# A token tower's opening: the embedding projected without its norm, dummy products first, late tiles' sums moved to VectorE and GpSimd

**Profiler page.** One profiled execution on the slowest core, in us unless ns is written; L12 is line 12 of the kernel. 1 busy time (PEld: TensorE's weight loads), 2 busy tenths in 40 slices (PEclk: granted clock), 3 DMA queues, 4 the chain that ended last, 5 costly groups with the idle time before them and its releaser, 6 DMA issues.

```text
span 172.2 us, 3898 instructions; the slowest of 8 cores (170.6 to 172.2 us)
## 1 busy us (share of the span) xinstructions
PE 148.9 (86%) x1556; PEld 79.1 (46%) x1556; DVE 102.4 (59%) x338; ACT 123.9 (72%) x161; POOL 39.2 (23%) x61
## 2 busy tenths in 40 slices
PE   0199898898899999999999999999998899988441
PEld 0099574463344544334445564434532253558320
DVE  4118979972153897872424447822485996536892
ACT  2210237699885799999998699898989999940290
POOL 4874002026800000458693000040002000000200
PEclk9999999999999999999999999999999999999975
DMA  3888859200000000000000000000000000000022
GB/s 43 166 154 119 117 110 184 66 0 4 0 0 4 2 0 4 2 4 2 4 0 0 4 0 4 0 4 0 0 4 0 0 6 0 0 4 0 0 91 91
DMA packets 3721, 5.13 MB, mean 30 GB/s; under 512 B 1100, under 2 KB 2968, under 8 KB 3704
## 3 DMA queue, kind: packets, MB, share of 16 engines
q1 hardware_dynamic: 3152, 4.09, 10.7%
q0 software_dynamic: 384, 0.79, 4.3%
q10 hardware_dynamic: 168, 0.01, 0.1%
HBM read 4.10 MB, written 0.79 MB: 28 GB/s over the span
## 4 chain that ended last, share of the span: by engine, by line
PE 63%; DVE 13%; ACT 12%; issue 3%; DMA 3%; POOL 3%; ACTq 1%; DVEq 0%
PE ps_o L1139 23%; PE ps_s L1108 13%; ACT probs L647 5%; ACT gelu L657 4%; DMA gelu<-in_L_tok_segm_table 3%; PE ps_j L1183 3%; PE ps_s L1077 3%; PE ps_j L1252 3%; PE ps_j L1210 2%; PE ps_j L1185 2%; PE ps_j L1287 2%; PE ps_s L1046 2%; PE ps_j L1222 1%; DVE kT L855 1%; DVE vq L815 1%
## 5 line engine op out<-in xcount | busy, mean ns | idle before, releaser
L647 ACT ACTIVATE probs<-ps_s 128x1024 f32<-128x1024 f32 x96 | 92.3, 1026 | 9.2 <-PE ps_s L1108 8.5
L1139 PE MATMUL ps_o<-probs,v_sb 128*32 128x256 f32 x768 | 53.4, 386 | 1.0 <-DVE qk_n L834 0.8
L1108 PE MATMUL ps_s<-qT,kT 64*128 64x256 f16 (+1 forms) x320 | 34.4, 295 | 1.5 <-ACT probs L647 1.1
L1139 PEld LDWEIGHTS ps_o<-probs,v_sb 128*32 128x32 f32 x768 | 19.0, 109 | 20.5 <-issue 10.5
L1108 PEld LDWEIGHTS ps_s<-qT,kT 64*128 64x128 f16 x320 | 11.3, 94 | 26.2 <-ACT probs L647 12.5
L574 POOL TENSOR_TENSOR h_all<-h_all,b_row 128x384 f32<-128x384 f32 (+1 forms) x3 | 4.1, 1353 | 66.4 <-DVE xq L944 66.4
L554 POOL TENSOR_TENSOR stack<-qk_n,stack 128x384 f16<-128x384 f32 x6 | 5.5, 925 | 44.5 <-DVE stack L843 25.9
L953 DVE TENSOR_SCALAR gelu<-gelu,ia,qlo 128x256 f32<-128x256 f32 (+1 forms) x18 | 7.6, 452 | 1.8 <-ACT gelu L657 1.8
L521 POOL DMA_INDIRECT o_nat<-in_L_tok_token_table,idx x8 | 7.8, 972 | 3.2 <-issue 1.9
L1210 PE MATMUL ps_j<-ident_h,stack 128*128 128x128 f16 x96 | 7.6, 220 | 0.7 <-DVE stack L849 0.3
L657 ACT ACTIVATE gelu<-ps_j,b_sb,s_sb 128x256 f32<-128x256 f32 (+1 forms) x14 | 8.0, 675 | 0.1
(11 more groups left out here) (189 smaller groups left out, 217.6 us busy)
## 6 DMA issues: line engine op xcount, KB each, us to landing
w_nat<-in_L_ffn_w SPq DMA_DIRECT2D x2, 576.0 KB, 12.3
h_all<-in_positions SPq DMA_DIRECT2D x2, 192.0 KB, 5.1
hn<-in_positions SPq DMA_DIRECT2D x1, 384.0 KB, 4.7
gelu<-in_L_ffn_alpha_a SPq DMA_DIRECT2D x1, 384.0 KB, 6.9
out<-h_all SPq DMA_DIRECT2D x1, 384.0 KB, 2.4
out<-h_all SPq DMA_DIRECT2D x2, 192.0 KB, 1.9
wqk_nat<-in_L_attn_qkv_weight SPq DMA_DIRECT2D x1, 288.0 KB, 5.9
wp<-in_proj_weight_t SPq DMA_DIRECT2D x1, 144.0 KB, 12.7
```

The source lines that it names most:

```text
L647: nc.scalar.activation(probs[:, u % PROBS, 2 * pair:2 * pair + 2], ps_s[:, 2 * pair:2 * pair + 2], ACT.Exp, scale=SCORE_SCALE).then_inc(ex ...
L1108: last = mm(to, kT[rows, head // 2, m * P:(m + 1) * P], qT[rows, head // 2, first:first + width], start=True, stop=True)
L1139: last = mm(ps_o[32 * j:32 * (j + 1), columns], v_sb[:, m, (GH * group + j) * VE:(GH * group + j) * VE + 2 * D], src, start=(n == 0 and ha ...
```

**Old kernel.**

| what | value |
|---|---|
| time, median of 3 runs | 175.05 us (174.86 to 175.2) |
| the profiled execution's own time | 174.01 us |
| its span, slowest core (all: 170.6 to 172.2 us) | 172.2 us |
| mean granted TensorE clock of the cores | 0.974 to 0.986 |
| busy: TensorE products, ScalarE, VectorE, GpSimd | 86%, 72%, 59%, 23% |
| the chain that ended last, by engine | TensorE 63%, VectorE 13%, ScalarE 12%, DMA 3%, GpSimd 3% |

**Reference program.**

```python
h = segm_table[segment_label] + positions + token_table[input_tensor]   # 1024 x 192 per core
def _layernorm(x, eps=1e-5):
    return (x - mean(x)) / sqrt(var(x) + eps)
def attention(x):                       # 12 heads of 16
    q, k, v = split(x @ qkv_weight.T)   # 192 -> 3 x 192
    q = layer_norm_of_each_head(q) * 16 ** -0.5    # the same norm, eps 1e-5, over 16
    k = layer_norm_of_each_head(k)
    return softmax(q @ k.T) @ v @ proj_weight.T
h = h + attention(_layernorm(h))
h = h + quantised_ffn(_layernorm(h))    # 192 -> 768, GELU, -> 192
```

**Patch.** The tiles are transposed and projected as embedded, with neither mean nor root taken off first. To stand for the mean, the rows of the weights lose their own mean over the 192 inputs: `M0` on VectorE for queries and keys, `M1` with the sums on VectorE, the subtraction on GpSimd and a transpose on TensorE (`U`) for values, which replaces the transposed copy that the host had passed in. The root's factor drops out of the head norm but for its epsilon, which becomes a share of each token's variance (`share`); the values are multiplied by the root when they are copied out (`C`). The roots of all tiles are now computed by GpSimd. A pair of tiles is turned in four transposes with overlapping columns and not three. For the late tiles GpSimd adds the positions to the token rows (`J`), TensorE places the segments only, and VectorE sums (`T2`, `T3`). Ten dummy products (five `d`) stand at the head of the list, and the list of the opening is put in another order.

```diff
@@ -96,56 +96,56 @@
 START = """
-e0 i p0 e1 K0 T0 p1 d d t0 t1 P02 z0 d d d N0 d N1 T1 t2 d d K1 t3 A0 P22 N2 N3 q0 r0 B0 r1 S02 p2 q1 A2 n0 u0 n1
-d w0 v0 p3 v1 B2 u1 w1 k0 q2 D0 z1 k1 r2 D1 r3 E0 q3 E1 T2 s T3 C0 u2 S22 u3 t4
+d d d d d M0 e0 T0 i d p0 t0 K0 K1 e1 p1 A0 t1 d P02 q0 B0 T1 r0 r1 q1 S02 z0 A2 u0 w0 q2 n0 n1 v0 v1 u1 d w1 t2
+B2 k0 D0 z1 q3 k1 E0 M1 t3 D1 J2 J3 z2 E1 p2 r2 s r3 T2 U0 p3 P22 C0 u2 S22
 """
 PLAN = """
-n2 n3 v2 t5 w2 w3 v3 k2 s h z2 k3 C2 s t6 z3 s E2 E3 D2 h t7 P44 h s s
-D3 s N4 h
-h s s h
-N5 h
-s A4
-h s s q4 B4 r4 r5 q5 s s
-A6 h h C4 N6 s
-r6 q6 B6 q7 r7 N7 s
-h h s C6 s s h h h
-S44 h v4 v5 s w4 k4 d z4 n4 v6 s h s h E4 w5 z5 s k5 s h
-w6 h v7 s k6 h w7 E5 k7
-E6 s s h h E7
-s h s s h n5 u4
-u5 h s h s
-c h h s s
...
@@ -182,7 +182,7 @@
 ALL_WORK = FIRST_WORK + WORK + LAST_WORK
-BY_ACT = {(k, t) for k in "AC" for t in range(TH)} | {("A", 4)} | {("D", 0), ("D", 2)} | {("G", LAST), ("O", LAST), ("I", LAST)}
+BY_ACT = {(k, t) for k in "AC" for t in range(TH)} | {("A", 4)} | {("D", 0), ("D", 2), ("U", 0)} | {("G", LAST), ("O", LAST), ("I", LAST)}
 def tiles_of(kind, at):
...
@@ -382,7 +385,9 @@
             job = (kind, (t,))
             here = slice(t * P, (t + 1) * P)
             if kind == "A":
-                return hnT[:, t // 2].rearrange("p k n -> p (k n)"), bank(job)[:, 0:3 * P]
+                return hT[:, t // 2].rearrange("p k n -> p (k n)"), bank(job)
+            if kind == "U":
+                return wv[:].rearrange("p k o -> p (k o)"), bank(job)[:, 0:2 * C]
             if kind == "C":
                 return (v_sb[:, t, 0:H * VE].rearrange("p (h e) -> p h e", e=VE)[:, :, 0:D],
                         bank(job)[:, 0:C].rearrange("p (h d) -> p h d", d=D))
...
@@ -452,15 +461,13 @@
             sp.dma_start(idx_in[:, 0], x_tok.rearrange("b (p j) -> p (b j)", j=TB)).then_inc(idx_loaded, 16)
             sp.dma_start(h_all[:, 0:2], pos_v[:, 0:2]).then_inc(pos_loaded[0], 16)
-            sp.dma_start(wqk_nat[:, :, 0:C], wqkv[0:2 * C].rearrange("(r p) c -> p r c", p=KC)).then_inc(wqk_loaded, 16)
+            sp.dma_start(wqk_nat[:], wqkv[0:2 * C].rearrange("(r p) c -> p r c", p=KC)).then_inc(wqk_loaded, 16)
             sp.dma_start(h_all[:, 2:TH], pos_v[:, 2:TH]).then_inc(pos_loaded[1], 16)
             sp.wait_ge(pos_loaded[1], 16)
             sp.dma_start(pos_sb[:, TH:TB], pos_v[:, TH:TB]).then_inc(pos_loaded[2], 16)
             sp.wait_ge(tok_gathered[1], 16)
-            sp.dma_start(wv[:, 0], wv_t[0:P]).then_inc(wv_loaded, 16)
-            for rows in (slice(0, CB), slice(CB, P)):
-                sp.dma_start(wv[rows, 1], wv_t[P:C]).then_inc(wv_loaded, 16)
+            sp.dma_start(wv_nat, wqkv[2 * C:3 * C].rearrange("(r p) c -> p r c", p=KC)).then_inc(wv_loaded, 16)
             for t in range(TH):
                 sp.wait_ge(tok_gathered[t], 16)
...
@@ -522,11 +529,11 @@
                     out=tok_rows[:, t], out_offset=None, in_=tok_table,
                     in_offset=bass.IndirectOffsetOnAxis(ap=idx[:, t:t + 1], axis=0)).then_inc(tok_gathered[t], 16)
-            def late_roots():
-
-                y, v, w, u = rn[:, TH:TB], vn[:, TH:TB], wn[:, TH:TB], wn2[:, TH:TB]
-
-                pool.wait_ge(variances_ready, 1)
+            def first_roots(first, n, turn):
+                here = slice(first, first + n)
+                y, v, w, u = rn[:, here], vn[:, here], wn[:, here], un[:, here]
+
+                pool.wait_ge(variances_ready, turn + 1)
                 link(nc.gpsimd.tensor_scalar(y.bitcast(I32), v.bitcast(I32), -0.5, MAGIC, ALU.mult, ALU.add))
                 link(nc.gpsimd.tensor_tensor(v, v, y, ALU.mult))
                 link(nc.gpsimd.tensor_tensor(w, v, y, ALU.mult))
...
@@ -537,15 +544,21 @@
                 link(nc.gpsimd.tensor_tensor(y, y, w, ALU.mult))
                 link(nc.gpsimd.tensor_tensor(w, v, y, ALU.mult))
                 link(nc.gpsimd.tensor_scalar(w, w, -0.5, 1.5, ALU.mult, ALU.add))
-                link(nc.gpsimd.tensor_tensor(y, y, w, ALU.mult))
-
-            def first_norm(t):
-                for to, of in parts_of(t):
-                    last = nc.gpsimd.tensor_tensor(hn[:, t, to], h_all[:, t, of],
-                                                   mv[:, t, 0:1].broadcast_to([P, of.stop - of.start]), ALU.subtract)
-                link(last)
-                nc.gpsimd.tensor_tensor(hn[:, t], hn[:, t], rn[:, t:t + 1].broadcast_to([P, C]), ALU.mult
-                                        ).then_inc(late_hn_ready, 1)
+                nc.gpsimd.tensor_tensor(y, y, w, ALU.mult).then_inc(rooted, 1)
+
+            def add_positions(i):
+
+                pool.wait_ge(pos_loaded[2], 16)
+                for t in (2 * i, 2 * i + 1):
+                    pool.wait_ge(tok_gathered[t], 16)
+                pair = tok_rows[:, 2 * i:2 * i + 2]
+                nc.gpsimd.tensor_tensor(pair, pair, pos_sb[:, 2 * i:2 * i + 2], ALU.add).then_inc(pos_added, 1)
+
+            def centre_values():
+
+                pool.wait_ge(value_means, 1)
+                nc.gpsimd.tensor_tensor(wv_nat, wv_nat, row_mean[:, 4:6].unsqueeze(2).broadcast_to([KC, 2, C]),
+                                        ALU.add).then_inc(values_centred, 1)
             def low_queries(t):
...
@@ -576,11 +589,15 @@
             unit_matrix(ident_h)
             unit_matrix(ident_b)
+            turns = 0
             for kind, at in ALL_WORK:
-                if kind == "P" and at[0] == TH:
-                    late_roots()
-                elif kind == "N" and at[0] >= TH:
-                    first_norm(at[0])
+                if kind == "P":
+                    first_roots(*at, turns)
+                    turns += 1
+                elif kind == "M" and at[0] == 1:
+                    centre_values()
+                elif kind == "J":
+                    add_positions(at[0])
                 elif kind == "z" and at[0] not in DVE_LOW:
                     low_queries(at[0])
                 elif kind == "Q":
...
@@ -604,27 +621,21 @@
                 act.wait_ge(hot_mm, 2)
                 nc.scalar.activation(hotT[:, 1], hot_psum(1), ACT.Copy).then_inc(late_hot_copied, 1)
-            def doubled_rows():
-
-                act.wait_ge(wqk_loaded, 16)
-                nc.scalar.activation(wqk_nat[:, :, C:C + CB], wqk_nat[:, :, P:C], ACT.Copy).then_inc(doubled, 1)
-
             def centred_weights(k):
                 act.wait_ge(cen_mm, k + 1)
                 nc.scalar.activation(wqk[:, k], centred_psum(k), ACT.Copy).then_inc(centred, 1)
-            def embedded_pair(i):
-
-                act.wait_ge(late_mm, i - 1)
-                nc.scalar.activation(h_all[:, 2 * i:2 * i + 2].rearrange("p t c -> p (t c)"), pair_psum(i), ACT.Copy
-                                     ).then_inc(late_embedded, 1)
-
             def copy_out(kind, t):
                 act.wait_ge(job_mm[kind], 1 if kind == "O" else t // 2 + 1 if kind == "A" else t + 1)
                 dst, src = copies(kind, t)
-                nc.scalar.activation(dst, src, ACT.Copy).then_inc(job_act[kind], 1)
+                if kind == "C":
+
+                    act.wait_ge(rooted, rooted_for(t))
+                    nc.scalar.activation(dst, src, ACT.Copy, scale=rn[:, t:t + 1]).then_inc(job_act[kind], 1)
+                else:
+                    nc.scalar.activation(dst, src, ACT.Copy).then_inc(job_act[kind], 1)
             def square(t):
...
@@ -778,6 +785,13 @@
                 pair = h_all[:, 2 * i:2 * i + 2]
                 tt(pair, tok_rows[:, 2 * i:2 * i + 2], pair, ALU.add).then_inc(embedded, 1)
+            def embed_late(i):
+
+                dve.wait_ge(placed_mm, i + 1)
+                dve.wait_ge(pos_added, i - 1)
+                tt(h_all[:, 2 * i:2 * i + 2], pair_psum(i).rearrange("p (t c) -> p t c", t=2),
+                   tok_rows[:, 2 * i:2 * i + 2], ALU.add).then_inc(late_embedded, 1)
+
             def first_stats(t):
                 dve.wait_ge(*((embedded, t // 2 + 1) if t < TH else (late_embedded, t // 2 - 1)))
...
@@ -790,22 +804,24 @@
                 link(last)
                 return ts(vn_[:, here], mv_[:, here, 1], EPS, None, ALU.add)
-            def first_roots(first, n):
+            def first_variances(first, n):
                 here = slice(first, first + n)
                 dve.wait_ge(measured, first + n)
-                last = variances(first, n, st, mv, vn)
-                if first == TH:
-
-                    last.then_inc(variances_ready, 1)
-                else:
-                    link(last)
-                    rsqrt(rn[:, here], vn[:, here], wn[:, here])
-
-            def first_norm(t):
-                for to, of in parts_of(t):
-                    last = ts(hn[:, t, to], h_all[:, t, of], mv[:, t, 0:1], rn[:, t:t + 1], ALU.subtract, ALU.mult)
-                last.then_inc(hn_ready, 1)
+                variances(first, n, st, mv, vn).then_inc(variances_ready, 1)
```

(161 more changed lines are left out.)

15 lines of the change are left out of this document (6 added, 9 removed).

**Estimate beforehand.** The 31 us before the exponentials were taken as the bound, TensorE being nearly always busy afterwards. A gain of 5.5 us up to the squares less 1.2 lost gave net 4.3 and 170.7 us, 8 in 10 between 168.0 and 173.8.

**After the run.** Change in run time: +1.2%.

| what | before | after |
|---|---|---|
| time, median of 8 runs | 174.73 us (174.0 to 175.2) | 176.8 us (175.91 to 177.57) |
| ratio after to before | | 1.0122, interval 1.0085 to 1.0159 |
| the profiled execution's own time | 174.01 us | 176.83 us |
| its span, slowest core | 172.2 us | 174.8 us |

The kernel became 1.2% slower; 170.7 us had been forecast.

What follows compares the result with a forecast made beforehand.

Steps and rivals of the forecast that it cites:

- The step that failed: Opening: first transposes wait only for placements, centrings and sum, at 12.0 instead of 18.50 us; 5.5 us taken up to the squares.
- Dummies keep TensorE fast: Opening, leading dummies: a placement costs 0.82 us instead of 1.65, each centring half of 1.86; gain 6.5 us.
- falls back to slow: Opening, other branch: TensorE idles to slow before 8.53; placements of 1.65 and centrings of 1.86 end at 15.6, gain 2.9 us.
- From squares to first exponential the same 8.9 us: From the squares on VectorE (22.60) to the first exponential (31.54): 8.9 us, the order there staying much the same.
- 1.2 us given back: Second scores wait for late sums on VectorE behind squares and roots of tiles 2 and 3: 1.2 us lost.
- forecast 4.3 us: Whole kernel: net gain of 4.3 us, from 5.5 up to the squares less 1.2 lost.
- The way to a slower time that was named: Longer VectorE and GpSimd chain holds second scores back some 6 us against 4.5 gained: 176.5 us; slower overall 0.11.

**Why the prediction was wrong.**

**The main cause.** The kernel became slower, 176.8 us against 174.73, because on cores 4, 5 and 7 the completion of TensorE's first products (second centring, second placement, first transposes) reached ScalarE and VectorE late, most of it only at 15 to 16 us, 4 to 5 us after the end in the products' records; the new opening needs these signals at 11 to 12 us. This late completion is called the hold here. In the profiled execution the held cores end at 174.0 to 174.8 us and the others at 168.0 to 171.0, and the slowest core is the time. Cores 4 to 7 were over 172.5 us in 23 of 32 spans (median 173.75 us), cores 0 to 3 in none. The hold goes with GpSimd's gathers of the late tiles' token rows, which are issued in the same stretch. On another chip, with only the plain loads moved behind the first transposes, the hold stayed on all of cores 4 to 7 (9 of 16 spans over 172.5 us, median 173.2; time 175.67 us, 1.4% over the kernel before). With the gathers moved there, and of the plain loads only those of the scales and the second layer's weights, it was on no core (4 of 40 spans, median 169.8). Without the dummy products at the head it stayed on two cores (176.19 us). That the hold goes when the gathers are moved is shown; GpSimd's two unit matrices moved with them and were not tried apart. By which way the gathers delay TensorE's signals, or the writes behind them, and why only on this die, is open. So is whether it happens unseen in the kernel before: that needs no signal of TensorE from its second placement to some 17 us.

**The step that failed.** The prediction put the first transposes at 12.0 us by adding up the lengths of the products ahead of them, and with that the sums of squares of the head norm 5.5 us earlier. It took the end of a product's record for the moment at which the next engine goes on, on every core, and put nothing for the signal between the two. On core 5 the signals came 4 to 5 us late: the squares came at 20.71 us, 0.9 us earlier than on the same core before (21.62), and the first exponential at 30.4, level with the kernel before (30.6). On core 0 the step held: squares at 15.77 us against 21.49 on the same core before, 5.7 us. Part of that was luck: the segment rows landed 0.6 us earlier than before on this core (first placement at 7.50 instead of 8.14), and from there to the first transposes it took 4.0 us where the sum had 3.5.

**Dummies keep TensorE fast: right.** The prediction had one branch in which the dummies leave TensorE fast and one in which it falls back to slow before the first placement, and leaned to the fast one. The placements took 0.92 and 0.84 us and the centrings 1.13 and 1.06. With the dummies at the head taken out they took 1.65 and 1.54 us, and 2.0 and 1.9, and the first transpose of core 0 ran at 13.70 us instead of 11.51. (The granted clock reads 1.00 from 8 to 12 us in both, so it is the lengths that show this, not that column.)

**From squares to first exponential the same 8.9 us: too short.** Core 0 took 10.3 us (15.77 to 26.1), against 8.9 before (21.49 to 30.4). TensorE waited 2.17 us for GpSimd's part of the first head norm, and then ran at half the clock from 22.5 to 26 us. What was left was 4.3 us at the first exponential, not 5.5.

**1.2 us given back: half of what it was.** The lead of core 0 fell from 4.3 us at the first exponential to 1.9 at the last, by 2.4. The wait of the second scores for the late sums, which the prediction named, was 0.65 us there, and the second exponential came only 0.4 us later after the first than before. Not foreseen was that GpSimd's roots, 3.3 us in small linked steps, come 1.40 us too late for the copy of the values of tiles 2 and 3; the fourth exponential lost 2.1 us by that step. One us more went at the end, at a granted clock of 0.81, and of a forecast 4.3 us core 0 had 0.9 left: 170.3 us against 171.2. That the change brings the 0.81 is not shown: the kernel before with only the ten dummies added had it on four cores, and three later kernels with the new opening, on another chip, on none.

**How much of the miss is which.** The core with neither the hold nor the granted clock of 0.81 near the end, core 6, ended at 168.0 us, 3.2 us ahead of the same core before, out of the forecast 4.3. In the kernel with only the plain loads moved, cores 0 to 3, without the hold, had a median span of 168.65 us against 170.9 of the same cores of the kernel before on that chip, a gain of some 2.2. So the gain that the prediction added up was there on such cores, at half to three quarters of its size. The hold, 3.1 to 5.0 us between cores with and without it in that kernel, turned the sign of the whole. Moving the gathers away did not bring the gain back as time: with the gathers moved but not the loads of the late positions and the value weights, the four shortest of ten executions stood at a ratio of 0.9997 (0.994 to 1.0054), and with all of them moved, the two shortest of twelve, 172.07 and 172.62 us, at 0.993 (0.9887 to 0.9973). Most executions of both had one to three cores late for another reason, so that their medians were 176.9 and 176.7 us. In the profiles these cores had their segment rows some 1.7 to 2 us late and then half the clock; what brings that is open too.

**The way to a slower time that was named.** The prediction said that a longer chain on VectorE and GpSimd could hold the second scores and make it 176.5 us (it put the opening's gain at 4.5 us there and at 5.5 in its own sum). The time is nearly right, by luck, as that is not what happened: what came behind the first exponential cost some 2 us, and cores without the hold, with this cost alone or with the 0.81 besides, ended at 168 to 171 us.

**What to carry to other kernels.**

A chain of short steps that go from TensorE to another engine and back depends on when signals arrive and not only on when products end. Look for waits that the profile puts down to no instruction of the core, and try what transfers under way at that time have to do with them: here moving gathers that weren't needed yet behind the first such step took these waits away, though not the time, as other cores then came late. Read the spans of all cores before any other row, and compare cores at a like granted clock: here four cores of eight had gained, and the time was that of the three with the hold. A lead won in the opening is worth what is left at the last exponential, so what the next buffers and roots wait for has to be added up as carefully as the opening itself.

**What the hardware showed that was not expected.**

- TensorE's completion can reach the other engines 4 to 5 us after the end in its record, for several products within 0.06 us of each other (15.73 and 15.79 us on core 5, for records that ended at 10.99 and 11.67). It was seen on cores 4 to 7 alone, in all four profiled kernels with the new opening and the late gathers issued in it, and in neither of the two that had moved them.
- About 2 us of idle TensorE can be followed by half the clock: 2.17 us before 21.23 on core 0, then a granted clock of 0.51 from 22.5 to 26 us; 1.99 us ahead of 9.22 in the run with gathers and loads moved, then 0.50 from 10.2 to 17.0 us. It need not be: on core 2 of the changed kernel 2.13 us before 21.80 left the clock at 1.00 up to 30 us.
- In the last 30 us six cores of the changed kernel were granted 0.81; from the last exponential to the end core 0 took 23.0 us with it, where cores 6 and 7 took 22.0 without. The Trainium skill, "TensorE: Matmul & The Clock Gate", section "Seeing it yourself", tells of a limiter that takes a whole die to 13/16 of the clock once three of its cores run dense products. The level agrees; the whole die does not: from 146 to 166 us core 5 had 0.81 and core 7, of the same die, 0.99.
